# First stage and routing rounds reordered with one power a round, last stage loaded on two queues with its last step in halves

## The diff under test

On ScalarE, VectorE, TensorE and GpSimd the calls of the first stage and of the routing rounds stand in another order. power2(i+2) and power3(i+1) become one instruction, powers(i+1), ahead of scatter(i). hidden(i-1, 0) stands behind choose(i), and hidden(i-1, 1) behind places(i) and variance2(i+2). attention(i+2) stands ahead of shared(i, 1), and squares(i+2) ahead of silu(i, 1). The second batch's chain, gram(7) and attention(2) move into round 0, and attention(1) has its own PSUM bank. In the last stage the second results are loaded on ScalarE's queue, the sum of an odd step is made by TensorE in PSUM and not by VectorE, and the last step is worked in two halves.

```diff
 
-        attn_ps = bank[0]
         ysh_ps = bank[1]
+
+        attn_ps = [bank[1] if i == 1 else bank[0] for i in range(STEPS)]
         xT_ps = bank[2]
...
-        z_ps = bank
+        z_ps = bank + bank[0:1]
...
+        units = [(n, 0, G) for n in range(STEPS - 1)] + [(STEPS - 1, 0, G // 2), (STEPS - 1, G // 2, G // 2)]
+        UNITS = len(units)
...
@@ -380,12 +382,11 @@
             for v in range(UNROLL):
                 sp.wait_ge(res_out[v], 16 * SLOTS // UNROLL)
             for s in range(STEPS):
-                for k, y in enumerate((first_y, second_y)):
-                    sp.dma_start(tiles(y, s), res_v[:, k, s * G:(s + 1) * G, :]).then_inc(y_in[s], 16)
-            for s in range(STEPS):
-                sp.wait_ge(sum_done, s + 1)
-                sp.dma_start(tiles(out_v, s), tiles(first_y, s)).then_inc(out_sent, 16)
-            sp.wait_ge(out_sent, 16 * STEPS)
+                sp.dma_start(tiles(first_y, s), res_v[:, 0, s * G:(s + 1) * G, :]).then_inc(y_in[s], 16)
+            for n, (s, at, count) in enumerate(units):
+                sp.wait_ge(sum_done, n + 1)
+                sp.dma_start(tiles(out_v, s)[:, at:at + count], tiles(first_y, s)[:, at:at + count]).then_inc(out_sent, 16)
+            sp.wait_ge(out_sent, 16 * UNITS)
 
         @block.gpsimd
         def _(gp):
...
@@ -453,37 +454,32 @@
                 link(nc.gpsimd.memset(empty_row[:], 0.0))
                 nc.gpsimd.memset(empty_row[:, P:P + 1].bitcast(I32), NOWHERE).then_inc(route_consts, 1)
 
-            def power2(i):
-                gp.wait_ge(vpe2_done, i + 1)
-                after(gp, x1_done, (i - 1) * G)
-                nc.gpsimd.tensor_tensor(rstd2[i % 2][:], vpe2[i % 2][:], mhalf[:], ALU.pow).then_inc(rstd2_done, 1)
-
-            def power3(i):
-                gp.wait_ge(vpe3_done, i + 1)
+            def powers(i):
+
+                u, lo, hi = i % 2, 0 if i >= 0 else 1, 2 if i + 1 < STEPS else 1
+                after(gp, vpe3_done, i + 1)
+                if i + 1 < STEPS:
+                    gp.wait_ge(vpe2_done, i + 2)
                 after(gp, xt_done, (i - 1) * G)
-                nc.gpsimd.tensor_tensor(rstd3[i % 2][:], vpe3[i % 2][:], mhalf[:], ALU.pow).then_inc(rstd3_done, 1)
-
-            def scatter(i, first, last):
-                for n in range(first, last):
+                after(gp, x1_done, i * G)
+                nc.gpsimd.tensor_tensor(rstd[u][:, lo:hi, :], vpe[u][:, lo:hi, :], mhalf[:, lo:hi, :],
+                                        ALU.pow).then_inc(powers_done, 1)
+
+            def scatter(i):
+                for n in range(G * TOPK):
                     nc.gpsimd.indirect_dma_start(
                         rows_d, bass.IndirectOffsetOnAxis(ap=slot[i % SRC][:, n // TOPK, n % TOPK:n % TOPK + 1], axis=0),
                         src[i % SRC][:, n % TOPK, n // TOPK, :], None).then_inc(rows_out[i % SRC], 16)
 
-            power2(0)
+            powers(-1)
             rest_of_constants()
-            power3(0)
-            power2(1)
-            power3(1)
+            powers(0)
             for i in range(STEPS):
+                if i + 1 < STEPS:
+                    powers(i + 1)
                 gp.wait_ge(src_x_done, i + 1)
                 gp.wait_ge(src_done, i + 1)
-                scatter(i, 0, 1)
-                if 0 < i < STEPS - 1:
-                    power3(i + 1)
-                scatter(i, 1, 5)
-                if i + 2 < STEPS:
-                    power2(i + 2)
-                scatter(i, 5, 8)
+                scatter(i)
 
             def store(j, v):
                 gp.wait_ge(eo_done, j * UNROLL + v + 1)
@@ -495,13 +491,15 @@
 
             slots(store, 0, gp)
 
-            for n in range(STEPS):
+            for n, (s, at, count) in enumerate(units):
                 u = n % 2
                 after(gp, sum_done, n - 1)
                 gp.wait_ge(sumsq4_done, n + 1)
-                nc.gpsimd.tensor_scalar(vpe2[u][:], sumsq[u][:], 1.0 / P, EPS, ALU.mult, ALU.add).then_inc(ln4_c, 1)
+                nc.gpsimd.tensor_scalar(vpe[u][:, 1, 0:count], sumsq[u][:, 0:count], 1.0 / P, EPS, ALU.mult,
+                                        ALU.add).then_inc(ln4_c, 1)
                 gp.wait_ge(ln4_c, 2 * n + 1)
-                nc.gpsimd.tensor_tensor(rstd2[u][:], vpe2[u][:], mhalf[:], ALU.pow).then_inc(ln4_c, 1)
+                nc.gpsimd.tensor_tensor(rstd[u][:, 1, 0:count], vpe[u][:, 1, 0:count], mhalf[:, 0, 0:count],
+                                        ALU.pow).then_inc(ln4_c, 1)
 
         @block.scalar
         def _(act):
...
                 nc.scalar.activation(gwT[:], gwT_ps, ACT.Copy).then_inc(prep_sb, 1)
+
+            def bias_copy():
                 nc.scalar.activation(ones_r[:], ones_row[:], ACT.Copy)
                 nc.scalar.activation(bias_hi[:], bc(bias_ps, 1, [1, G, C]), ACT.Copy).then_inc(bias_ready, 1)
 
...
@@ -594,43 +594,46 @@
 
             for s in range(QS):
                 normalise(s, 0, G)
-                if s == 1:
-                    weights()
+            weights()
             gram_copy(0)
-            normalise(4, 0, 2)
+            bias_copy()
             chain_copy(0, 1, T1)
-            normalise(4, 2, G)
             LT_copy()
-            normalise(5, 0, 2)
+            normalise(4, 0, 1)
             chain_copy(0, 3, R_sb)
-            normalise(5, 2, G)
             chain_copy(0, 4, A_sb)
+            normalise(4, 1, G)
+            squares(0)
+            squares(1)
+            normalise(5, 0, G)
             normalise(6, 0, G)
-            squares(0)
-            normalise(7, 0, G)
-            squares(1)
-            gram_copy(1)
-            chain_copy(1, 1, T1)
-            act.wait_ge(shared_in, 48)
-            centre_down(E, 0)
-            chain_copy(1, 3, R_sb)
-            chain_copy(1, 4, A_sb)
 
             for i in range(STEPS + 1):
                 if i < STEPS:
                     xT_copy(i)
+                    second_rows(i)
+                    if i == 0:
+                        normalise(7, 0, G)
                     tanh(i)
-                    second_rows(i)
+                    if i == 0:
+                        squares(2)
+                        gram_copy(1)
+                        chain_copy(1, 1, T1)
                     silu(i, 0)
+                    if i == 0:
+                        chain_copy(1, 3, R_sb)
+                        chain_copy(1, 4, A_sb)
+                    elif i + 2 < STEPS:
+                        squares(i + 2)
                     silu(i, 1)
                 if i > 0:
                     ysh_copy(i - 1)
-                if i + 2 < STEPS:
-                    squares(i + 2)
+                if i == 0:
+                    act.wait_ge(shared_in, 48)
+                    centre_down(E, 0)
+                    act.wait_ge(gu_in, 32)
+                    act.wait_ge(down_in, 16 * E)
                 if i < STEPS:
-                    if i == 0:
-                        act.wait_ge(gu_in, 32)
-                        act.wait_ge(down_in, 16 * E)
                     high(i)
                     centre_down(i, i + 1)
 
@@ -659,11 +662,15 @@
             row_high(0, 1)
             slots(routed, 1, act)
 
-            for n in range(STEPS):
+            for v in range(UNROLL):
+                act.wait_ge(res_out[v], 16 * SLOTS // UNROLL)
+            for s in range(STEPS):
+                act.dma_start(tiles(second_y, s), res_v[:, 1, s * G:(s + 1) * G, :]).then_inc(y_in[s], 16)
+            for n, (s, at, count) in enumerate(units):
                 u = n % 2
                 act.wait_ge(z_mm, n + 1)
                 after(act, ln4_c, (n - 1) * 2)
-                for i in range(G):
+                for i in range(count):
                     last = nc.scalar.activation(junk[u][:, i, :], z_ps[n][:, i * P:(i + 1) * P], ACT.Square,
                                                 accum_out=sumsq[u][:, i:i + 1])
                 last.then_inc(sumsq4_done, 1)
...
@@ -691,41 +698,37 @@
                 nc.vector.tensor_tensor(Gm[b][:], chain_ps[b], headmask[:].rearrange("p h k -> p (h k)"),
                                         ALU.mult).then_inc(chain_sb[b], 1)
 
-            stats1(0)
-            stats1(1)
-            stats1(2)
+            for n in range(QS):
+                stats1(n)
             xnT_copy(0)
-            stats1(3)
+            stats1(4)
             xnT_copy(1)
+            stats1(5)
+            xnT_copy(2)
+            dve.wait_ge(metric_ready, 2)
+            dve.wait_ge(ubigT_mm, 1)
+            nc.vector.tensor_tensor(metric[:], ubigT_ps, udiag[:], ALU.add).then_inc(metric_ready, 1)
+            xnT_copy(3)
             dve.wait_ge(bias_ready, 1)
             nc.vector.tensor_tensor(bias_lo[:], bc(bias_ps, 1, [1, G, C]), bias_hi[:].bitcast(F32),
                                     ALU.subtract).then_inc(bias_ready, 1)
-            xnT_copy(2)
-            stats1(4)
-            xnT_copy(3)
-            dve.wait_ge(metric_ready, 2)
```

(161 more changed lines are left out.)

## The program it belongs to

```python
def _layernorm(x, axis=-1, eps=1e-05):
    m = jnp.mean(x, axis=axis, keepdims=True)
    v = jnp.var(x, axis=axis, keepdims=True)
    return (x - m) / jnp.sqrt(v + eps)
...
        proj_bnwk = jnp.einsum('bwc,nck->bnwk', in_sequence_bwc, proj_nck)
        pm_bnwk = jnp.einsum('bnwk,nkl->bnwl', proj_bnwk, metric_nkk)
        dots_bnww = jnp.einsum('bnwl,bnvl->bnwv', pm_bnwk, proj_bnwk)
        nudged_bnwk = jnp.einsum('bnwv,bnvk->bnwk', dots_bnww, proj_bnwk)
        nudged_bwc = nudged_bnwk.transpose(0, 2, 1, 3).reshape(B, W, C)
        return nudged_bwc @ mixer_w.T + mixer_b
...
        logits = xt @ gate_w.T
        _, idx = jax.lax.top_k(logits + beta, K)
        probs = jax.nn.sigmoid(jnp.take_along_axis(logits, idx, axis=-1))
        c = jnp.zeros((B, E), xt.dtype).at[jnp.arange(B)[:, None], idx].add(probs)
        g = jnp.einsum('bh,ehm->bem', xt, gate_proj_w)
        u = jnp.einsum('bh,ehm->bem', xt, up_proj_w)
        h = jax.nn.silu(g) * u
        eo = jnp.einsum('bem,emh->beh', h, down_proj_w)
        combined = jnp.einsum('beh,be->bh', eo, c)
        sg = jnp.einsum('bh,ehm->bem', xt, shared_gate_w)
        su = jnp.einsum('bh,ehm->bem', xt, shared_up_w)
        sh = jax.nn.silu(sg) * su
        shared_out = jnp.einsum('bem,emh->beh', sh, shared_down_w).sum(axis=1)
        return (combined + shared_out).reshape(B0, S0, H0)
...
    x = x + _layernorm(_L0_attn_ref(_layernorm(x, axis=-1), ...))
    x = x + _layernorm(_L0_ffn_ref(_layernorm(x, axis=-1), ...))
```

## Baseline

| what | before |
|---|---|
| median of 3 runs | 309.22 us (306.95 to 311.77) |
| profiled execution, its time | 307.8 us |
| its span | 305.9 us |
| busy: PE, DVE, ACT, POOL | 239.0, 165.4, 135.7, 180.4 us |
| first logits product (L989) of rounds 0 to 6 on the chain of waits | 44.11, 56.76, 71.63, 85.15, 98.67, 112.19, 125.71 us |
| end of the last scatter's transfer, on the chain | 154.35 us |
| first matmul of the routed stage (L1070) on the chain | 159.97 us |
| last store of the routed stage issued, on the chain | 274.14 us |
| granted TensorE clock, 55 to 150 us | 0.77 to 0.91 |

### One profiled run, no edit

The page is one execution under the profiler, slowest core; times in us unless marked ns, Lnnn a source line. Parts: engine busy times, 40 slices in busy tenths (PEclk is TensorE's granted clock), DMA queues, the critical chain, the costliest instruction groups (busy, mean ns, idle before and its releaser), DMA issues.

```text
span 305.9 us, 5882 instructions
## 1 busy us (share of the span) xinstructions
PE 239.0 (78%) x1281; PEld 175.1 (57%) x1282; DVE 165.4 (54%) x707; ACT 135.7 (44%) x502; POOL 180.4 (59%) x225
## 2 busy tenths in 40 slices
PE   0567879596785959579429999999999999988640
PEld 0455754363545536355418888888888888863110
DVE  3176455556664656667404555555555565640790
ACT  2735352535435262542304555555555555530650
POOL 6355313858787686867701666666666566671780
PEclk9998677687979798897766999999999999999995
DMA  7791000101111111112322233332323223205951
GB/s 185 224 321 30 10 0 9 44 33 50 35 44 46 36 36 44 44 39 71 106 70 46 80 91 86 83 91 75 91 71 90 78 72 89 71 26 175 372 209 69
DMA packets 28341, 26.33 MB, mean 86 GB/s; under 512 B 7046, under 2 KB 22163, under 8 KB 28320
## 3 DMA queue, kind: packets, MB, share of 16 engines
q1 hardware_dynamic: 21456, 17.41, 19.4%
q0 software_dynamic: 4352, 8.53, 8.4%
q10 hardware_dynamic: 2512, 0.14, 0.5%
HBM read 14.84 MB, written 11.75 MB: 87 GB/s over the span
## 4 chain that ended last, share of the span: by engine, by line
PE 62%; ACT 9%; POOL 8%; DMA 6%; issue 5%; DVE 4%; SPq 2%; ACTq 2%; POOLq 0%; DVEq 0%
PE bank L1011 11%; PE bank L1090 10%; PE bank L1070 6%; PE bank L1072 6%; PE bank L1071 6%; PE bank L1082 5%; POOL expert_rows L468 4%; PE bank L950 3%; PE bank L989 3%; PE bank L1021 3%; ACT work L551 3%; PE bank L1047 3%; DMA xnT<-expert_results 2%; PE bank L946 2%; DMA beta_bc<-in_L_ffn_beta 2%
## 5 line engine op out<-in xcount | busy, mean ns | idle before, releaser
L491 POOL DMA_INDIRECT expert_results<-eo,rowt x72 | 70.7, 982 | 52.7 <-issue 29.7
L468 POOL DMA_INDIRECT expert_rows<-src,slot x64 | 63.6, 994 | 24.7 <-issue 18.9
L867 DVE TENSOR_TENSOR work<-work,bank 128x256 f32<-128x256 f32 x72 | 30.4, 422 | 48.6 <-ACT work L648 48.6
L648 ACT ACTIVATE work<-bank 128x256 f32<-128x256 f32 x72 | 27.6, 383 | 52.2 <-PE bank L1072 52.2
L1011 PE MATMUL bank<-xT,gu_f 128*128 128x512 f32 x64 | 45.0, 844 | 0.0
L1090 PE MATMUL bank<-down,work 128*128 x288 | 44.5, 277 | 0.1
L1090 PEld LDWEIGHTS bank<-down,work 128*128 128x128 f32 x288 | 37.9, 192 | 1.0 <-issue 0.7
L1070 PE MATMUL bank<-gu_hi,rh 128*128 x72 | 35.4, 492 | 1.9 <-DVE rl L859 1.3
L1072 PE MATMUL bank<-gu_hi,rl 128*128 x72 | 29.2, 405 | 0.0
L1071 PE MATMUL bank<-gu_lo,rh 128*128 x72 | 29.0, 402 | 0.0
L1082 PE MATMUL bank<-ident,work 128*128 128x128 f32 x144 | 28.1, 277 | 0.9 <-issue 0.5
(11 more groups left out here) (154 smaller groups left out, 423.3 us busy)
## 6 DMA issues: line engine op xcount, KB each, us to landing
rowt<-expert_rows SPq DMA_DIRECT2D x72, 66.0 KB, 1.9
X<-n_L_attn_in_sequence_bwc SPq DMA_DIRECT2D x8, 256.0 KB, 5.7
X<-expert_results SPq DMA_DIRECT2D x8, 256.0 KB, 5.1
xnT<-expert_results SPq DMA_DIRECT2D x8, 256.0 KB, 6.0
out<-X SPq DMA_DIRECT2D x8, 256.0 KB, 2.5
expert_results<-eo,rowt POOLq DMA_INDIRECT x72, 2.3
gu_f<-in_L_ffn_gate_proj_w SPq DMA_DIRECT2D x1, 1024.0 KB, 5.8
gu_f<-in_L_ffn_up_proj_w SPq DMA_DIRECT2D x1, 1024.0 KB, 8.6
```

Source lines behind the costliest of these rows:

```text
L468: nc.gpsimd.indirect_dma_start(rows_d, bass.IndirectOffsetOnAxis(ap=slot[i % SRC][:, n // TOPK, n % TOPK:n % TOPK + 1], axis=0), src[i % S ...
L491: nc.gpsimd.indirect_dma_start(res_d, bass.IndirectOffsetOnAxis(ap=rowt[v][:, P:P + 1].bitcast(U32), axis=0), eo[v][:], None, bounds_check ...
L867: nc.vector.tensor_tensor(hid[v % 2], sgate[v % 2], gu_ps[v % 2][:, M:2 * M], ALU.mult).then_inc(slot_hid, 1)
```

## Forecast, written ahead of the run

The prediction took rounds 1 to 5 to be bound by one loop over TensorE and ScalarE, 13.5 us a round. It summed +21 - 3.5 + 8 + 7 - 3 = +30 on 309, expecting 338 us (322 to 352).

## Timing with the edit

The edit cost 16.8% of the run time.

| what | before | after |
|---|---|---|
| median | 310.32 us (306.76 to 312.80, 10 runs) | 362.82 us (357.54 to 364.44, 10 runs) |
| ratio to before | | 1.1675, 95% interval 1.159 to 1.176 |
| span of the profiled execution | 305.9 us | 358.3 us |
| first logits product of rounds 0 and 1 | 44.11, 56.76 us | 35.70, 59.28 us |
| that of round 6 | 125.71 us | 169.41 us |

The change makes the kernel slower by 17%. By stretches of the chain: first stage -8.4 us, round 0 +10.9, rounds 1 to 5 +41.2, from the logits of round 6 to the last scatter +8.4, routed stage -0.7, last stage +1.1. Together that is +52.5, which but for rounding is the difference of the spans. The ratio is that of the fast executions, those within 1.5% of the fastest of their kernel.

The account below looks back on a forecast made before the run.

Parts of the forecast that it names:

- The direction and the waits: Rounds 1 to 5: TensorE stands 2.8 us before shared(i, 0), another 2.0 before shared(i, 1); slower, chance 0.89.
- the 0.55 that was forecast: Ahead of high and the next xT_copy: ysh_copy, 0.60 us, comes onto the path while squares leave that place, -0.55 us.
- 4.3 us more a round: Rounds 1 to 5: each round takes 4.3 us more than before, +21 us over five rounds.
- the length of a round, 17.8 us: Rounds 1 to 5: a round takes about 17.8 us, where the loop before took 13.5 us.
- the upper end of 352 us: Whole kernel: top of the range 322 to 352 us, given 8 chances in 10.
- First stage and round 0: Before round 1: first logits some 3.5 us earlier; second chain, gram(7), attention(2), squares(2) and centre_down(E) inside round 0, +8.
- The end of the rounds: Logits(6) to the last scatter: GpSimd-bound 25.3 us becomes about 33 with the two longer rounds, +7 us.
- The last stage: End of the kernel: it loses additions and half a step, -3 us.
- The merged power: GpSimd in the rounds: one power instruction saves 1 us a round, off the path.
- the forecast's way to the other side: Rounds: hidden waits overlap work taken as serial, rounds fall to GpSimd's 11.2 us, about 290 us total; faster had chance 0.06.

## Review

### Why the time was forecast too low, and why it went up

**The main cause.** The change moves hidden(i-1, 0) on VectorE behind choose(i), and hidden(i-1, 1) behind places(i) and variance2(i+2), while TensorE's shared(i, 0) and shared(i, 1) still need them, since there is one bank each for their results. With these calls (and low, which follows them) put back in the changed kernel and nothing else it took 310.7 us (1.008 of before, 1.003 to 1.014), where the changed one took 362.8; with nothing but these calls and low moved in the kernel before, behind choose and behind places, it took 355.5 us (1.148 of before, 1.134 to 1.163). Of the 52.5 us between the profiled executions 41.2 lie in rounds 1 to 5: 22.4 are idle time of TensorE and 18.8 its slower clock.

**The direction and the waits: right.** The prediction said that TensorE would stand 2.8 us between the logits and shared(i, 0), and 2.0 us between attention and shared(i, 1). The trace after has 2.84 and 2.12 us, both ended by hidden. It also put ysh_copy, 0.6 us, on the path; there it stands, and with the squares gone from there the wait ahead of the logits is 2.55 us and no longer 3.10, the 0.55 that was forecast. Its 4.3 us more a round make 21 us over rounds 1 to 5, and TensorE's idle time in them grew by 22.4 us, from 15.4 to 37.8. The Trainium skill, "PSUM — Partial Sum Buffer", section "Engine vs sequencer instructions", says that VectorE's queue is strictly first in, first out, and that matmuls start in program order; the trace agrees: hidden(i-1, 0), whose own inputs were ready, started at 104.17 us, right behind the last step of choose at 104.03, and shared(i, 0) stood until it was done.

**The step that failed: the length of a round, 17.8 us.** It took the durations of TensorE's products from a round of the kernel before and kept them. Measured was 22.0 us. The 4 us missing in each round are TensorE's clock: over rounds 1 to 5 the granted clock fell from 0.86 to 0.65 of full speed, and the same products took 72.3 us of busy time and not 53.5. The four instructions of one shared call took 3.5 to 3.8 us twice a round, nearly all of it at 1.2 GHz, where a call took 2.8 us in the round used for the sum; in the round from 101.0 us attention took 2.08 and not 1.16, and shared_down 2.99 and not 1.95. This 18.8 us is what put the time beyond the upper end of 352 us. The Trainium skill, "TensorE: Matmul & The Clock Gate", section "HAM oscillation — how this bites in real kernels", describes a loop in which TensorE waits for a DMA longer than it works: it falls to half its rate in each wait, and each run of matmuls starts slow. The trace agrees on the loss, with a granted clock of 0.57 to 0.75 in rounds that stand still three times, but here the waits, 2.1 to 2.8 us, were shorter than the two long runs between them, of 7 us each.

**That the clock hangs on what TensorE does in its waits was shown.** Three more products of 512 columns a round, put into TensorE's idle times of the changed kernel, took no wait away, and the time fell from 362.8 to 347.4 us; the granted clock in rounds 1 to 5 rose from 0.65 to 0.78 and a round fell from 22.0 to 19.5 us. The clock did not come back whole, to the 0.86 of before. The sum of the idle times does not settle the clock, however. With only hidden(i-1, 0) put back, TensorE was idle for 23.6 us in these rounds, had a clock of 0.60, and the kernel took 349.0 us; with only hidden(i-1, 1) moved up it was idle for 23.9 us, had 0.75, and took 339.4 us. In the first, waits of about 2.1 and 2.55 us cut every round into runs of 9 and 7 us, all slow; in the second, TensorE went on without a stop from shared(i, 0) to shared_down, 9 to 11 us, and the later part of it ran at 2.4 GHz. Where the wait stands thus counted for 15.5 us in rounds 1 to 5, in one trace of each; of the kernels' times 9.6 us are left, since the first logits of the second came at 40.50 us and those of the first at 34.40, with the same first stage at a lower clock. Why just these stretches are granted the full clock stays open.

**First stage and round 0: the sum nearly right, the parts not.** The prediction had the logits of round 0 come 3.5 us earlier and round 0 grow by 8 us. In the profiled execution they came 8.4 us earlier (35.70 against 44.11 us), and round 0 grew by 10.9 us. Together +2.5 where +4.5 was forecast. How much earlier is in part a matter of the clock and not of the order: the five traces that have the new first stage put the first logits at 33.5 to 40.5 us, and in the two latest attention(0) took 2.08 us and not 1.16. Round 0 took 23.6 to 24.3 us in all five, 12.65 before. The early start is worth nothing, because the second batch's chain, which stood ahead of round 0, now stands inside it: in the changed kernel with hidden put back, the logits of round 0 start at 33.54 us and those of round 1 at 57.16, against 56.76 before. This is read from the traces; the first stage wasn't tried apart.

**The end of the rounds: near.** From the logits of round 6 to the last scatter +7 was forecast, +8.4 measured. The forecast's own lengths, 25.3 and about 33 us, were 25.3 and 33.7 from the end of these logits to the start of the last scatter's transfer; their difference is nearer 8 than the 7 that entered the sum.

**The last stage: wrong in sign, small.** Forecast was -3 us for the additions and the half step; measured +1.1. VectorE's additions of steps 0, 4 and 6, before and then after:

```profile
281.50 0.69 DVE L885 TENSOR_TENSOR X<-X,xnT 128x512 f32<-128x512 f32 x1 [7.51 <-DMA xnT<-expert_results]
...
288.32 0.69 DVE L885 TENSOR_TENSOR X<-X,xnT 128x512 f32<-128x512 f32 x1 [0.24 <-DMA xnT<-expert_results]
...
291.60 0.68 DVE L885 TENSOR_TENSOR X<-X,xnT 128x512 f32<-128x512 f32 x1
```

```profile
332.87 0.69 DVE L897 TENSOR_TENSOR X<-X,xnT 128x512 f32<-128x512 f32 x1 [7.46 <-DMA xnT<-expert_results]
...
340.47 0.69 DVE L897 TENSOR_TENSOR X<-X,xnT 128x512 f32<-128x512 f32 x1 [1.49 <-DMA xnT<-expert_results]
...
343.15 0.68 DVE L897 TENSOR_TENSOR X<-X,xnT 128x512 f32<-128x512 f32 x1
```

Counted from the first load's issue (277.66 and 329.02 us) they start at 3.8, 10.7 and 13.9 us before and at 3.9, 11.5 and 14.1 after; that of step 2 starts at 7.2 in both. The second queue issues the loads sooner, but they come no sooner: the load of the second results takes 8.4 us in the median from issue to landing, where it took 6.0. Up to step 4 the stage waits for data, so additions taken from VectorE bring nothing there. While the loads run the DMA engines move some 275 to 430 GB/s in either kernel. That the transfers share what bandwidth there is was read from these numbers; neither the second queue nor the half step was tried apart.

**What the rest of the change brings.** Nothing that can be called a gain: with hidden in its old place the kernel is 0.3 to 1.4% slower than before. The merged power was forecast to save GpSimd 1 us a round; it takes 1.67 us where two powers took 1.04 us each, so it saves 0.4, off the path in rounds 1 to 5 of the changed kernel. With hidden in its old place it stands on the chain of waits in the rounds too, with 2.5% of the span, and the scatters with 11.8%. Even there a round took 13.8 us, so the 11.2 us of GpSimd, to which the forecast's way to the other side let the rounds fall, were not reached.

### What to carry to other kernels

When a call is moved behind another on an in-order engine, look up who waits for the moved call's result, and add what now stands ahead of it to that engine's path; a consumer with a single buffer feels every microsecond. If this puts new waits of a few microseconds between short runs of TensorE, don't carry its durations over: price its products once more at the low clock, here 3.78 us for two products of 512 columns that otherwise take 1.9 to 2.8. Where the waits stand can matter as well as their sum.

### What was not expected of the hardware

More matmuls made the kernel faster: 21 added products took it from 362.8 to 347.4 us. And a wait taken away lowered the granted clock in the rounds, from 0.65 to 0.60, so that 14.2 us less idle time there gave only 8.8 us (110.1 to 101.3 us for rounds 1 to 5). A power on GpSimd over 128 x 8 values took 1.67 us, where 128 x 4 took 1.04.
